# Local attention scores kept with the opposite sign, the minimum used as the bias of the exponential

## The edit

The fused operation computes (scores + mask) * -1 and keeps the minimum in `nm`, which is the negated maximum; the exponential multiplies its input by -1 before it adds the bias. The tile `mx`, the semaphore `s_max` and the function `negative` are gone, 72 instructions on each core, and the exponential waits for `s_mx` directly.

```diff
-    mx = [sb(f"mx{i}", [128, HL]) for i in range(2)]
...
         def sim(t, pair):                                  # ScalarE
-            act.wait_ge(s_max, pos(t, pair))
+            act.wait_ge(s_mx, pos(t, pair))
...
-                y = eng.activation(z, z, ACT.Exp, bias=nm[t % 2][:, hh:hh + 1], accum_out=sm[t % 2][:, hh:hh + 1])
+                y = eng.activation(z, z, ACT.Exp, scale=-1.0, bias=nm[t % 2][:, hh:hh + 1], accum_out=sm[t % 2][:, hh:hh + 1])
...
                 y = eng.tensor_tensor_reduce(...,          # VectorE
-                                             m[:, k, :].rearrange("p k n -> p (k n)"), 1.0, LOWEST, ALU.add, ALU.max, mx[t % 2][:, hh:hh + 1])
+                                             m[:, k, :].rearrange("p k n -> p (k n)"), -1.0, -LOWEST, ALU.add, ALU.min, nm[t % 2][:, hh:hh + 1])
             y.then_inc(s_mx, 1)
-
-        def negative(t, pair):
-            o = 2 * pair
-            dve.wait_ge(s_mx, pos(t, pair))
-            if t - 2 >= Q0:
-                dve.wait_ge(s_exp, pos(t - 2, pair))
-            eng.tensor_scalar(nm[t % 2][:, o:o + 2], mx[t % 2][:, o:o + 2], -1.0, None, ALU.mult).then_inc(s_max, 1)
...
             on(sim, n - 2, 0)
             on(rotate_half, n, 1)
-            on(negative, n - 2, 0)
             on(sim, n - 2, 1)
             on(qk_lo, n - 1, 1)
-            on(negative, n - 2, 1)
             if n >= EARLY:
                 on(lengths, n)
             on(recip, n - 2, 0)
             on(sim, n - 2, 2)
-            on(negative, n - 2, 2)
             on(out, n - 4)
             on(sim, n - 2, 3)
             on(recip, n - 2, 1)
-            on(negative, n - 2, 3)
             on(recip, n - 2, 2)
```

More of the change, by code:

```diff
@@ L1263, in local_layer @@
     s_qs, s_ks = ph.sems("q_stacked", 2), ph.sems("k_stacked", 3)
-    s_max, s_exp, s_rc, s_norm, s_half = (ph.sem(n) for n in ("max", "exp", "recip", "normed", "out_half"))
+    s_exp, s_rc, s_norm, s_half = (ph.sem(n) for n in ("exp", "recip", "normed", "out_half"))
     s_pc, s_oh, s_ol, s_res = (ph.sem(n) for n in ("pT_copied", "o_hi", "o_lo", "res"))
@@ L1623, in out @@
             eng.tensor_tensor(x, G[1][:, D:2 * D], x, ALU.add).then_inc(s_res, 1)
-        of_queries = (sim, negative, recip, o_lo, out)
+        of_queries = (sim, recip, o_lo, out)
         def on(f, t, *args):
```

## The computation

```python
def local_attention(q, k, v):            # 8 heads of 64, windows of 128 queries, 256 keys
    bq = q.reshape(b, h, w, WINDOW, d) * QK_SCALE
    bk, bv = look_around(bk), look_around(bv)
    sim = jnp.einsum('bhwid,bhwjd->bhwij', bq, bk)
    mask = (i < j) | (i > j + WINDOW) | (j == -1)
    sim = jnp.where(mask, -jnp.finfo(sim.dtype).max, sim)
    attn = jax.nn.softmax(sim, axis=-1)
    out = jnp.einsum('bhwij,bhwjd->bhwid', attn, bv)
```

## Where the time went without the edit

| what | us |
|---|---|
| median of 3 runs | 1049.66 |
| the profiled execution, its own time | 1047.55 |
| span of its slowest core | 1045.8 |
| TensorE busy, share of the span | 938.1 (90%) |
| VectorE busy | 806.6 (77%) |
| ScalarE busy | 613.1 (59%) |
| GpSimd busy | 315.5 (30%) |

### Profiler output for the unedited kernel

The page is one execution under the profiler, slowest core; times in us unless marked ns, Lnnn a source line. Parts: engine busy times, 40 slices in busy tenths (PEclk is TensorE's granted clock), DMA queues, the critical chain, the costliest instruction groups (busy, mean ns, idle before and its releaser), DMA issues. The chain is left out here.

```text
span 1045.8 us, 20254 instructions; the slowest of 8 cores (1041.2 to 1045.8 us)
## 1 busy us (share of the span) xinstructions
PE 938.1 (90%) x7618; PEld 552.0 (53%) x7618; DVE 806.6 (77%) x1877; ACT 613.1 (59%) x1061; POOL 315.5 (30%) x295
## 2 busy tenths in 40 slices
PE   4889999999999999999998888897889878896887
PEld 2543333433333333333333766776779767776787
DVE  5787877778888888888840678998875589997874
ACT  2444656556666666666675446776843456776642
POOL 2650030000000000000000457887330358884340
PEclk9988999999999999999999898998999999998999
DMA  7421201110111311111000244533320254535000
GB/s 208 142 91 29 49 7 28 32 27 10 29 30 32 90 31 31 31 31 28 7 8 10 77 119 111 142 92 91 103 69 8 69 119 109 134 92 147 8 16 31
DMA packets 54368, 65.89 MB, mean 63 GB/s; under 512 B 15331, under 2 KB 36030, under 8 KB 54206
## 3 DMA queue, kind: packets, MB, share of 16 engines
q1 hardware_dynamic: 54270, 64.59, 24.1%
HBM read 29.70 MB, written 6.17 MB: 34 GB/s over the span
## 5 line engine op out<-in xcount | busy, mean ns | idle before, releaser
L662 ACT ACTIVATE a_pr<-a_w 128x1024 f32<-128x1024 f32 (+1 forms) x288 | 281.0, 977 | 164.6 <-PE a_w L498 122.1
L782 DVE TENSOR_REDUCE a_mx<-a_b 128x1 f32<-128x512 f32 x335 | 222.3, 687 | 52.8 <-PE a_b L475 52.5
L512 PE MATMUL a_po<-a_pr,a_v 128*32 128x288 f32 x2048 | 176.6, 415 | 1.9 <-ACT a_pr L662 1.2
L493 PE MATMUL a_w<-a_qp,a_kp 99*128 99x512 bf16 (+3 forms) x768 | 174.6, 329 | 2.6 <-DMA a_qp<-a_row 2.5
L475 PE MATMUL a_b<-a_kp,a_qp 96*128 96x512 bf16 x550 | 169.0, 388 | 7.8 <-DVE a_bo L921 2.8
L789 DVE CUSTOM_DVE_ANT_0 a_junk<-a_b,a_gw 128x512 bf16<-128x512 f32 x184 | 126.4, 687 | 31.4 <-PE a_b L475 24.1
L963 POOL CAST a_pk<-a_nm 128x9 bf16<-128x9 f32 x16 | 3.1, 194 | 396.8 <-PE a_b L475 222.2
L493 PEld LDWEIGHTS a_w<-a_qp,a_kp 99*128 99x128 bf16 x768 | 70.2, 98 | 87.4 <-issue 13.9
L1719 POOL TENSOR_TENSOR l_p<-l_p,l_rc 128x512 f32<-128x512 f32 (+1 forms) x72 | 98.5, 1394 | 22.1 <-DVE l_rc L1608 22.1
L475 PEld LDWEIGHTS a_b<-a_kp,a_qp 96*128 96x128 bf16 x550 | 32.8, 97 | 125.4 <-issue 113.1
L1472 ACT ACTIVATE l_p<-l_p,l_nm 128x256 f32<-128x256 f32 (+1 forms) x144 | 71.1, 495 | 45.4 <-DVE l_nm L1601 45.3
(11 more groups left out here) (257 smaller groups left out, 1632.0 us busy)
## 6 DMA issues: line engine op xcount, KB each, us to landing
l_keys<-l_queries SPq DMA_DIRECT2D x114, 128.0 KB, 2.4
l_queries<-l_queries SPq DMA_DIRECT2D x76, 128.0 KB, 2.4
k_parts<-raw SPq DMA_DIRECT2D x8, 384.0 KB, 2.5
a_kp<-k_parts SPq DMA_DIRECT2D x16, 192.0 KB, 3.6
raw<-in_wqkv SPq DMA_DIRECT2D x6, 512.0 KB, 5.1
raw<-in_w SPq DMA_DIRECT2D x2, 1408.0 KB, 7.6
l_tab<-in_rotary SPq DMA_DIRECT2D x19, 128.0 KB, 2.3
xk<-in_x SPq DMA_DIRECT2D x4, 512.0 KB, 5.6
```

Source lines behind the costliest of these rows:

```text
L493: m = eng.matmul(w[:, o:o + w_], kp[s][0:99, kb * 128:kb * 128 + 128], qp[s][0:99, q:q + w_], start=bk not in begun, stop=True, skip_group ...
L512: m = eng.matmul(po[32 * j:32 * j + 32, 0:NP4], v[:, kb, g, :], pr[:, o:o + NP4], start=kb == 0, stop=kb == NK - 1, skip_group_check=True)
L662: t = eng.activation(pr[:, o:o + w], wide[n % 2][:, 0:w], ACT.Exp, scale=0.25)
L782: t = eng.tensor_reduce(mx[g % 2][:, qb, c:c + 1], banks[i], X, ALU.max)
```

## Timing with the edit

Faster: a run takes 1.5% less time than it did.

The kernel took 1032.18 us (median of 9 runs) after the change and 1048.72 us before it (median of 10 runs beside them): a ratio of 0.9845, 95% interval 0.9829 to 0.9860, so 16 us or 1.5% faster. In the two profiled executions the spans of the eight cores have a mean of 1043.4 us before and 1023.5 us after.

The account below looks back on a forecast made before the run. The prediction took VectorE as never free in mid windowed attention (9.87 us of every 10), with GpSimd the limit after the change. 15 steps x 1.2 us = 18 us off 1049.66 us gave 1032 us, range 1022 to 1043 us.

Parts of the forecast that it names:

- The middle of the windowed attention is where the change acts: In mid windowed attention VectorE is never free, 9.87 us of every 10; the change takes away 72 small VectorE instructions there.
- Most of the 31.5 us of negations is waiting for GpSimd: On VectorE, a two-column instruction of 1.15 us looks held until GpSimd's addition ends; GpSimd then idles 1.44 us every step.
- The rival: Named only with the follow-up runs, no chance given: the step between maximum and exponential, or 72 more instructions, costs.
- Not all of the 31.5 us is saved: In the windowed attention GpSimd becomes the limit, with 12.94 us of its own work per step in a 14.27 us period.
- The period becomes about 13.1 us: Step of the windowed attention, 1.2 us less than 14.27 us.
- 12.94 us of work: GpSimd's own work per step of the windowed attention: 2.91 + 6.46 + 1.18 + 2.39 us.
- 0.2 us for the held clamp: VectorE's clamp before GpSimd's power, if held back like the negation, adds some 0.2 us to the period.
- Little is gained in the first and last steps: At both ends of the windowed attention other waits rule, so little is gained; no size given.
- The 15 periods counted: Of the 18 scored tiles of both layers some 15 lie in the full pipeline, each saving 1.2 us.
- 18 us off 1049.66: Whole kernel: 15 x 1.2 = 18 us saved from 1049.66 us, forecast 1032 us.
- The strongest case against it: Fused operation with a minimum, or exponential with a scale, slower by say 0.3 us on each of 144: about 1075 us.
- the upside: Period falls with VectorE's work by all 31.5 us, to 1018 us, if GpSimd's products shorten when VectorE disturbs them less.

## Afterwards

### Why the prediction was right, and where a term of it was off

The main cause of the measured gain: in the middle of each windowed attention a negation of two columns on VectorE was held until GpSimd's addition ended (it took 1.15 us, 0.17 us when nothing holds it). VectorE's sums and clamp, for which GpSimd's power waits, came that much later, and GpSimd idled 1.44 us in each step of the full pipeline. Without the negation the step fell from 14.27 to 12.94 us. Two runs show it from both sides. With two instructions of the same kind back at the two early places, read and waited for by no one, the step was again 14.27 us and the mean span of a core, from its first to its last instruction, 1044.0 us, where the kernel before has 1042.5 and the kernel after 1024.6. With all 72 negations kept where they were, but written as a reduction, which is not held (0.14 us), the step was 12.94 us and the mean span 1026.2 us, against 1042.9 us for the kernel before beside it.

Point by point:

- *The middle of the windowed attention is where the change acts.* Right: on the mean core 10.1 us of the difference lie in eight periods of layer 0 and 9.9 us in seven of layer 1, which is all of the 19.9 us.
- *Most of the 31.5 us of negations is waiting for GpSimd.* Right: on core 2, 22 of the 72 were held, 14 until the addition ended, 6 until the table product ended (0.70 us) and 2 until a row product ended, and 19.4 us of the 31.5 are what they took above 0.17 us. The rival, that the step between maximum and exponential or the number of instructions is what costs, fell: two unread instructions early in the step gave back the whole gain, the same two late in the step nothing (1024.9 us), and the reduction kept step and number and lost only about 1.6 us against the kernel after. That 1.6 us compares executions that were not taken side by side, so it is not settled whether the step itself costs anything.
- *Not all of the 31.5 us is saved, as GpSimd becomes the limit.* Right: GpSimd is busy 12.83 us of the new period of 12.94, and with its table product shortened by 0.54 us the period fell, though by only 0.34 us, to 12.60, where TensorE's rows leave no idle time. But not all of GpSimd's time is its own work, as the prediction had it: its four row products took 6.45 us together, where one that meets no product of VectorE takes 1.04 us.
- *The period becomes about 13.1 us: 12.94 us of work, and 0.2 us for the held clamp.* Both terms were some 0.1 us too large. The clamp is held (0.54 us, not 0.17), but it ended at 680.78 us, only 0.03 us behind the addition, and the power started at 680.86 us, 0.11 us behind the addition. And the 12.94 us adds up lengths that overlap a little at their ends: GpSimd was busy 12.83 us of the step, before and after. So the period is 12.83 + 0.11 = 12.94 us, and the saving 1.33 us a step where 1.2 was taken; over 15 steps that is 20 us, not 18, and the mean core shows 19.9 in the two profiled executions.
- *Little is gained in the first and last steps.* The 15 periods counted include some of these: on core 2 the first two of layer 0 gave 0.82 and 1.15 us, and the first of layer 1 took 0.25 us longer than before.
- *The time, 1032 us, as 18 us off 1049.66.* Measured 1032.18. It agrees to 0.2 us partly by luck: the medians differ by 16.5 us, and the kernel before took 1048.72 us in its ten executions, not 1049.66. The 18 us was a saving of any one core; in the two profiled executions the mean core came down by 19.9 us but the slowest, which sets the time, by 17.1, and the mean span over all executions by 17.9 (1042.5 to 1024.6).
- *The strongest case against it, a slower form of the fused operation or the exponential.* It did not come: 408 and 498 ns after, 409 and 495 ns before. Nor did the upside, in which GpSimd's four products shorten: they took 6.46 us before and 6.45 after.

The holding agrees with the Trainium skill, page "SBUF — State Buffer", section "Who interferes with whom", in what it says of the forms: the multiplication by a constant can take the pair of ports that VectorE shares with GpSimd, a product with both inputs in SBUF contends with GpSimd's reads, and a reduction on trn2 never contends. The trace agrees on all three for two columns: 1.15, 1.14 and 0.14 us beside GpSimd's addition.

### What to carry to other kernels

Compare the end of a small VectorE instruction that is many times its usual length with the end of GpSimd's running instruction; where they coincide, the busy time is a wait, and what matters is which instruction stands behind it in VectorE's order. It can be removed, moved under a GpSimd instruction that does not hold it, or written in a form that is not held: here each of the first and third brought the step from 14.27 to 12.94 us. The gain ends where the other engine is full, so add up that engine's busy time in one period first, and look whether a third is near it: here TensorE was busy 12.67 us of the new 12.94.

### What the runs showed of the hardware

- Two columns on VectorE beside GpSimd's addition of 1024 columns: 1.15 us as a multiplication by a constant, 1.14 us as a product of two tiles, 0.14 us as a reduction. Beside GpSimd's power of 16 columns, which takes 2.91 us, the first two took 0.15 to 0.17 us, unless they started as it ended: a multiplication at 665.69 us of the kernel before, just as GpSimd began a row product, took 1.08 us. What holds is thus not any running GpSimd instruction. The Trainium skill, page "SBUF — State Buffer", section "Who interferes with whom", calls the pair of ports an exclusive lock for the whole instruction; the power here does not act as one (0.16 us beside it), and the measurement decides.
- Large products of both engines overlap in the rows, but their ends look like turns. Before the change, VectorE's product of 1024 columns (L1567), both inputs in SBUF, took 1.23 us beside no product of GpSimd, and 1.99 us when it started under one. Of GpSimd's two products in the merged row below, the first took 1.05 us, about what one takes alone (1.04), and the second, which started under VectorE's, 2.03 us:

```profile
624.71 1.23 DVE L1567 TENSOR_TENSOR raw<-raw,l_ri 128x1024 f32<-128x1024 f32 x1 [2.76 <-POOL l_ri L1712]
```

```profile
694.57 3.03 POOL L1719 TENSOR_TENSOR l_p<-l_p,l_rc 128x512 f32<-128x512 f32 x2
694.72 1.99 DVE L1567 TENSOR_TENSOR raw<-raw,l_ri 128x1024 f32<-128x1024 f32 x1
```

On the eight cores, before and after, VectorE's product started under one of GpSimd's 208 times. In 192 of them it ended 1.07 to 1.09 us behind the end of that one; in the other 16 GpSimd's next two products, 1.03 us each, went first as well, and it took 4.10 us. So it seems to wait for the end of a product of GpSimd, and a product of GpSimd for its end; no run was made to test this.

- GpSimd's product of two columns took 0.64 us and that of 256 columns 1.18 us.
